# Two matrix streams of a graph kernel: table load, weights, Gram rows and last store in another order

**Profiler page.** One profiled execution on the slowest core, in us unless ns is written; L12 is line 12 of the kernel. 1 busy time (PEld: TensorE's weight loads), 2 busy tenths in 40 slices (PEclk: granted clock), 3 DMA queues, 4 the chain that ended last, 5 costly groups with the idle time before them and its releaser, 6 DMA issues.

```text
span 131.4 us, 2219 instructions
## 1 busy us (share of the span) xinstructions
PE 128.0 (97%) x777; PEld 114.0 (87%) x777; DVE 95.4 (73%) x173; ACT 90.0 (69%) x168; POOL 54.4 (41%) x57
## 2 busy tenths in 40 slices
PE   7999999999999999999999999999999999999991
PEld 2999978888899889988998899889988998899881
DVE  0496997892777977887688768876987598759701
ACT  0909998998666866776677667666766676677640
POOL 2005985895356036503650365037403740374000
PEclk9999999999999999999999999999999999999999
DMA  4998142242000000000000000000000000000044
GB/s 140 299 385 293 29 80 56 42 82 40 0 5 0 0 0 0 0 0 0 0 0 0 0 0 0 5 0 0 0 0 0 0 0 0 0 5 0 0 160 160
DMA packets 7462, 5.85 MB, mean 45 GB/s; under 512 B 4640, under 2 KB 5664, under 8 KB 7456
## 3 DMA queue, kind: packets, MB, share of 16 engines
q1 hardware_dynamic: 7168, 5.38, 13.3%
q10 hardware_dynamic: 288, 0.39, 0.9%
HBM read 3.67 MB, written 1.05 MB: 36 GB/s over the span
## 4 chain that ended last, share of the span: by engine, by line
PE 97%; DVE 0%; issue 0%; DVEq 0%
PE bank L714 43%; PE bank L655 20%; PE bank L662 10%; PE bank L609 6%; PE bank L647 5%; PE bank L615 5%; PE bank L622 3%; PE bank L745 2%; PE bank L725 1%; PE bank L641 1%; PE bank L629 1%; DVE x_sb L594 0%; DVEq L593 0%
## 5 line engine op out<-in xcount | busy, mean ns | idle before, releaser
L221 POOL TENSOR_TENSOR p_mid<-p_hi,p_neg_lo 128x512 fp32r<-128x512 f32 x28 | 36.3, 1297 | 51.1 <-DVE p_neg_lo L522 51.1
L714 PE MATMUL bank<-near,proj_hi 128*128 128x512 f32 x124 | 38.5, 392 | 0.0
L714 PE MATMUL bank<-near,proj_lo 128*128 128x512 f32 x124 | 38.2, 389 | 0.0
L522 DVE SCALAR_TENSOR_TENSOR p_neg_lo<-p_hi,p_up 128x512 fp32r<-128x512 f32 x28 | 19.4, 693 | 15.4 <-ACT p_hi L350 14.7
L350 ACT ACTIVATE p_hi<-p_up 128x512 fp32r<-128x512 f32 x28 | 17.7, 633 | 16.4 <-DVE p_up L515 16.4
L714 PEld LDWEIGHTS bank<-near,proj_lo 128*128 128x128 f32 x124 | 23.3, 188 | 5.0
L714 PEld LDWEIGHTS bank<-near,proj_hi 128*128 128x128 f32 x124 | 22.8, 188 | 4.3
L359 ACT CAST proj_hi<-xyz_sb 128x512 fp32r<-128x512 f32 x28 | 17.2, 620 | 8.7 <-DVE xyz_sb L530 8.7
L515 DVE SCALAR_TENSOR_TENSOR p_up<-bank,p_slope 128x512 f32<-128x512 f32 x28 | 19.2, 686 | 3.2 <-ACT p_slope L346 3.2
L655 PE MATMUL bank<-w_neg_lo,p_neg_lo 128*128 128x256 f32 x112 | 21.4, 283 | 0.0
L655 PE MATMUL bank<-w_hi,p_hi 128*128 128x256 f32 x112 | 21.4, 283 | 0.0
(11 more groups left out here) (62 smaller groups left out, 115.5 us busy)
## 6 DMA issues: line engine op xcount, KB each, us to landing
xyz_sb<-in_ctx_dram SPq DMA_DIRECT2D x6, 256.0 KB, 6.9
x_sb<-in_x_dram SPq DMA_DIRECT2D x2, 512.0 KB, 6.1
out_dram<-x_sb SPq DMA_DIRECT2D x3, 256.0 KB, 2.0
w_sb<-in_fside_BxSxS_dram SPq DMA_DIRECT2D x2, 256.0 KB, 6.8
xyz_sb<-in_ctx_dram ACTq DMA_DIRECT2D x1, 256.0 KB, 3.9
out_dram<-x_sb SPq DMA_DIRECT2D x2, 128.0 KB, 1.7
xyz_sb<-in_ctx_dram SPq DMA_DIRECT2D x1, 128.0 KB, 2.2
xyz_sb<-in_ctx_dram ACTq DMA_DIRECT2D x1, 128.0 KB, 2.2
```

Source lines behind the costliest of these rows:

```text
L221: nc.gpsimd.tensor_tensor(p_mid[b][:, t, :], p_hi[b][:, t, :].bitcast(F32), p_neg_lo[b][:, t, :].bitcast(F32), ALU.add).then_inc(p_mid_rea ...
L522: nc.vector.scalar_tensor_tensor(out=p_neg_lo[b][:, t, :], in0=p_hi[b][:, t, :].bitcast(F32), scalar=UP, in1=p_up[b][:, t, :], op0=ALU.mul ...
L714: mm = nc.tensor.matmul(points[b][o][:, :], part[:, m, rows(o)], near[b][:, m, :], start=False, stop=(h == 1 and part is proj_lo[b] and i ...
```

**Starting point.**

| what | us |
|---|---|
| time before, median of 3 (lowest, highest) | 134.0 (133.42, 134.13) |
| the profiled execution's own time | 133.22 |
| its span | 131.4 |
| TensorE busy | 128.0 (97%) |
| VectorE / ScalarE / GpSimd busy | 95.4 / 90.0 / 54.4 |
| share of the chain that ended last on TensorE | 97% |
| longest idle time that TensorE's weight loads had, waiting for an xyz tile | 0.8 |
| ScalarE's function table load, starting at 3.28 | 1.28 |
| granted TensorE clock, share of full | 1.00 |

**Computes.**

```python
def layer(xyz, points, w_center, w_neighbor):      # xyz (2,512,512), points (2,256,512), w (2,256,256)
    sq = jnp.sum(xyz * xyz, axis=1)
    d2 = sq[:, :, None] + sq[:, None, :] - 2.0 * jnp.einsum('bdn,bdm->bnm', xyz, xyz)
    _, idx = jax.lax.top_k(-d2, 8)                  # 8 nearest of 512 points
    for i in range(NUM_BLOCKS):
        shortcut = points
        p = leaky_relu(points, 0.01)
        g = take_neighbours(p, idx)
        c = jnp.einsum('oi,bin->bon', w_center[i], p)
        gn = jnp.einsum('oi,bikn->bokn', w_neighbor[i], g)
        points = (c + gn.sum(axis=2)) / 9.0 + shortcut
    return points
# reference(): two such layers, the same xyz and the same weights for center and neighbour
```

**Patch.** ScalarE makes the constant `taken_bias` itself, right after it has issued its two loads, and waits for that result; it used to be a GpSimd memset. The loads of the weights are issued ahead of those of x. ScalarE makes the four scaled weight tiles (`high`, `ninth`) right after the split of xyz, ahead of everything on the norms, and GpSimd makes `w_neg_lo` ahead of `gram_less`. On TensorE row 0 of the wide Gram is taken with all its parts before row 1, and the norms are spread after the hi part of row 0 instead of after hi and neg_lo. The transposes of batch 0's keys come one diagonal tile sooner; for batch 1, row 0 of the Gram is taken ahead of row 2's block, and its norms are spread in the middle of row 0. The last store's second half is made in two pieces of 128 columns, stored by SyncE's and by ScalarE's queue.

```diff
--- before.py
+++ after.py
@@ -104,7 +104,7 @@
         mid_ps = [bank[6], bank[7]]
 
         diag_ps = [bank[5], bank[2]]
-        right_ps = [[bank[6][:, 0:3 * P], bank[0][:, 0:2 * P], bank[0][:, 3 * P:4 * P]],
+        right_ps = [[bank[6][:, 0:3 * P], bank[0][:, 0:2 * P], bank[3][:, 3 * P:4 * P]],
                     [bank[3][:, 0:3 * P], bank[1][:, 0:2 * P], bank[0][:, 2 * P:3 * P]]]
         right_mid_ps = [bank[7][:, 0:3 * P], bank[1][:, 2 * P:4 * P]]
         norm_row_ps = [bank[4], bank[7]]
@@ -123,6 +123,7 @@
         x_loaded = sems("x_loaded", B)
         out_stored = sem("out_stored")
         consts_ready = sem("consts_ready")
+        bias_ready = sem("bias_ready")
         diag_done = sems("diag_done", B)
         xyz_hi_ready = sem("xyz_hi_ready")
         xyz_neg_lo_ready = sem("xyz_neg_lo_ready")
@@ -174,7 +175,7 @@
         block = ctx.enter_context(nc.Block())
 
 
-        RIGHT_ORDER = (2, 0, 1)
+        RIGHT_ORDER = ((2, 0, 1), (0, 2, 1))
 
         def rows(r):
             return slice(r * P, (r + 1) * P)
@@ -193,10 +194,10 @@
             sp.dma_start(xyz_sb[0][:, 0, 0:N // 2], xyz_tiles[0, 0, :, 0:N // 2]).then_inc(first_loaded, 16)
             for t in (1, 3):
                 sp.dma_start(xyz_sb[0][:, t, :], xyz_tiles[0, t]).then_inc(xyz_loaded[0][t], 16)
+            for s in range(W_COUNT):
+                sp.dma_start(w_sb[:, s, :, :], wT[s].rearrange("(t q) o -> q t o", q=P)).then_inc(w_loaded, 16)
             for b in range(B):
                 sp.dma_start(x_sb[b][:, :, :], x[b].rearrange("(t q) n -> q t n", q=P)).then_inc(x_loaded[b], 16)
-            for s in range(W_COUNT):
-                sp.dma_start(w_sb[:, s, :, :], wT[s].rearrange("(t q) o -> q t o", q=P)).then_inc(w_loaded, 16)
             for t in range(DT):
                 sp.dma_start(xyz_sb[1][:, t, :], xyz_tiles[1, t]).then_inc(xyz_loaded[1][t], 16)
 
@@ -208,10 +209,12 @@
             for b, t in ((0, 0), (0, 1), (1, 0)):
                 sp.wait_ge(out_copied[b], t + 1)
                 sp.dma_start(out[b, rows(t), :], x_sb[b][:, t, :]).then_inc(out_stored, 16)
-            for k, columns in enumerate(parts_of_last):
-                sp.wait_ge(last_copied[k], 1)
-                sp.dma_start(out[1, rows(1), columns], x_sb[1][:, 1, columns]).then_inc(out_stored, 16)
-            sp.wait_ge(out_stored, 16 * (B * CT + 1))
+            sp.wait_ge(last_copied[0], 1)
+            sp.dma_start(out[1, rows(1), parts_of_last[0]], x_sb[1][:, 1, parts_of_last[0]]).then_inc(out_stored, 16)
+
+            sp.wait_ge(last_copied[1], 1)
+            sp.dma_start(out[1, rows(1), rows(2)], x_sb[1][:, 1, rows(2)]).then_inc(out_stored, 16)
+            sp.wait_ge(out_stored, 16 * (B * CT + 2))
 
         @block.gpsimd
         def _(pool):
@@ -246,11 +249,15 @@
                                             ident[:, :], ALU.add).then_inc(near_ready[b], 1)
 
             nc.gpsimd.memset(ident[:, :], 0.0).then_inc(consts_ready, 1)
-            nc.gpsimd.memset(taken_bias[:, :], TAKEN_BIAS).then_inc(consts_ready, 1)
-            pool.wait_ge(consts_ready, 2)
+            pool.wait_ge(consts_ready, 1)
             nc.gpsimd.affine_select(out=ident[:, :], in_=ident[:, :], compare_op=ALU.not_equal, fill=1.0,
                                     base=0, pattern=[[-1, P]], channel_multiplier=1).then_inc(consts_ready, 1)
 
+            pool.wait_ge(w_hi_ready, W_COUNT)
+            for s in range(W_COUNT):
+                pool.wait_ge(w_ninth_ready, s + 1)
+                nc.gpsimd.tensor_tensor(w_neg_lo[:, s, :, :], w_hi[:, s, :, :].bitcast(F32), w_ninth[:, s, :, :],
+                                        ALU.subtract).then_inc(w_neg_lo_ready, 1)
             for r in range(2):
                 columns = slice((r + 1) * P, N)
                 pool.wait_ge(norm_row_copied[0], 1)
@@ -262,11 +269,6 @@
             first_p(1)
             late_keys(1)
             add_self(0)
-            pool.wait_ge(w_hi_ready, W_COUNT)
-            pool.wait_ge(w_ninth_ready, W_COUNT)
-            for s in range(W_COUNT):
-                nc.gpsimd.tensor_tensor(w_neg_lo[:, s, :, :], w_hi[:, s, :, :].bitcast(F32), w_ninth[:, s, :, :],
-                                        ALU.subtract).then_inc(w_neg_lo_ready, 1)
             pool.wait_ge(w_hi_eps_ready, W_COUNT)
             pool.wait_ge(w_neg_lo_ready, W_COUNT)
             for s in range(W_COUNT):
@@ -325,7 +327,7 @@
                                          bias=neg_half_norm[:, b, r:r + 1]).then_inc(late_gram_ready[b], 1)
 
             def late_right(b):
-                act.wait_ge(right_done[b], RIGHT_ORDER.index(2) + 1)
+                act.wait_ge(right_done[b], RIGHT_ORDER[b].index(2) + 1)
                 nc.scalar.activation(late_gram[:, b, 2, :], right_ps[b][2], ACT.Identity,
                                      bias=neg_half_norm[:, b, 2:3]).then_inc(late_gram_ready[b], 1)
 
@@ -385,39 +387,41 @@
             xyz_tiles = xyz.rearrange("b (t q) n -> b t q n", q=P)
             act.dma_start(xyz_sb[0][:, 0, N // 2:N], xyz_tiles[0, 0, :, N // 2:N]).then_inc(xyz_loaded[0][0], 16)
             act.dma_start(xyz_sb[0][:, 2, :], xyz_tiles[0, 2]).then_inc(xyz_loaded[0][2], 16)
+
+            nc.scalar.mul(taken_bias[:, :], nc.const_aps.tensor(1.0, [P, 1], F32), TAKEN_BIAS).then_inc(bias_ready, 1)
+            act.wait_ge(bias_ready, 1)
             act.wait_ge(first_loaded, 16)
             for t in range(DT):
                 act.wait_ge(xyz_loaded[0][t], 16)
                 nc.scalar.mul(xyz_hi[t], xyz_sb[0][:, t, :], SHRINK / ROOT_UP).then_inc(xyz_hi_ready, 1)
+            act.wait_ge(w_loaded, 16 * W_COUNT)
+            high(0)
+            high(1)
+            ninth(0)
+            ninth(1)
             late_grams(0)
+            late_right(0)
+            copy_norm_row(0)
             scale_gram(0)
-            copy_norm_row(0)
+            first_parts(0, 0)
             scale_gram(1)
-            late_right(0)
-            first_parts(0, 0)
             first_parts(0, 1)
-            act.wait_ge(w_loaded, 16 * W_COUNT)
-            ninth(0)
             copy_keyT(0, 1)
             first_parts(1, 0)
             copy_keyT(0, 2)
             first_parts(1, 1)
             copy_keyT(0, 3)
-            high(0)
-            high(1)
-            late_grams(1)
-            copy_norm_row(1)
-            late_right(1)
-            act.wait_ge(consts_ready, 3)
-            make_near(0, 0)
-            make_near(0, 1)
-            make_near(0, 2)
-            ninth(1)
-            make_near(0, 3)
-            copy_keyT(1, 1)
             act.wait_ge(w_hi_ready, W_COUNT)
             for s in range(W_COUNT):
                 nc.scalar.mul(w_hi_eps[:, s, :, :], w_hi[:, s, :, :].bitcast(F32), EPS).then_inc(w_hi_eps_ready, 1)
+            late_grams(1)
+            copy_norm_row(1)
+            make_near(0, 0)
+            late_right(1)
+            make_near(0, 1)
+            make_near(0, 2)
+            copy_keyT(1, 1)
+            make_near(0, 3)
             copy_keyT(1, 2)
             copy_keyT(1, 3)
             first_split_hi(0, 0)
@@ -441,11 +445,13 @@
                 nc.scalar.copy(x_sb[b][:, t, :], points[b][t][:, :]).then_inc(out_copied[b], 1)
             act.wait_ge(last_mixed[0], 1)
             nc.scalar.copy(x_sb[1][:, 1, parts_of_last[0]], last_ps[0]).then_inc(last_copied[0], 1)
+            act.wait_ge(last_copied[1], 2)
+            act.dma_start(out[1, rows(1), rows(3)], x_sb[1][:, 1, rows(3)]).then_inc(out_stored, 16)
 
         @block.vector
         def _(dve):
             def half_norms(b):
-                dve.wait_ge(consts_ready, 3)
+                dve.wait_ge(consts_ready, 2)
                 dve.wait_ge(diag_done[b], 1)
                 for r in range(NT):
                     nc.vector.scalar_tensor_tensor(
@@ -467,7 +473,7 @@
                     key(b, r, rows(r), diag_ps[b][:, rows(r)]).then_inc(diag_keys_made[b], 1)
 
             def right_keys(b, r):
-                dve.wait_ge(right_done[b], RIGHT_ORDER.index(r) + 1)
+                dve.wait_ge(right_done[b], RIGHT_ORDER[b].index(r) + 1)
                 key(b, r, slice((r + 1) * P, N), right_ps[b][r]).then_inc(keys_made[b], 1)
 
             def split_xyz(t):
@@ -484,7 +490,7 @@
 
             def wide_keys(r):
                 columns = slice((r + 1) * P, N)
-                dve.wait_ge(right_done[0], RIGHT_ORDER.index(r) + 1)
+                dve.wait_ge(right_done[0], RIGHT_ORDER[0].index(r) + 1)
                 dve.wait_ge(gram_less_ready, r + 1)
                 nc.vector.scalar_tensor_tensor(
                     out=keys[0][:, r, columns], in0=right_mid_ps[r], scalar=-UP, in1=gram_less[:, r, columns],
@@ -545,15 +551,15 @@
                 join(1, 1, s)
                 split_lo(1, 0, s)
 
-
-            for t in range(DT - 1):
-                split_xyz(t)
+            split_xyz(0)
             mid_xyz(0)
+            split_xyz(1)
             mid_xyz(1)
-            split_xyz(DT - 1)
```

(31 more changed lines are left out.)

**Effect.** The kernel now needs 1.1% more time.

| | before | changed |
|---|---|---|
| median, us | 133.88 (133.36 to 134.13, 6 runs) | 135.21 (134.69 to 135.49, 6 runs) |
| ratio to before | | 1.0106, 95% interval 1.0077 to 1.0134 |
| profiled execution's own time and span | 133.22, 131.4 | 135.38, 133.6 |
| TensorE's share of the chain that ended last | 97% | 83% |

The change makes the kernel 1.3 us slower, clear of the noise. The time lies in the range of the prediction, 1.0 us above the 134.2 us that it gave. It is still the same time within 2%, but the forecast spoke of no real difference, and the loss is a real one.

What follows compares the result with a forecast made beforehand. The prediction took TensorE to bound the kernel, with 97% of the chain its own work. Two waits and a tail saving, 134.0 + 0.3 + 0.3 - 0.3, were given as about 134.2 us, range 133.1 to 135.4.

Steps and rivals of the forecast that it cites:

- TensorE is bound, no matmul goes, so nothing can be won in the middle: TensorE, Gram stage through all steps: no gap and no matmul removed, so gain only from the first xyz wait or tail.
- The transposes of row 1 come 0.9 us sooner and wait 0.3 us: TensorE, transposes of keys row 1: start moves from 15.52 to 14.6, keys finished at 15.1, a wait of 0.3 us.
- The spread of batch 1's norms comes at about 18.4 us, the half norms at 18.94, which is another 0.3 us: TensorE, batch 1's norms: spread moves from 19.6 to about 18.4, half norms complete only at 18.94, another 0.3 us.
- GpSimd is free at 11.5 us, so w_neg_lo ahead of gram_less makes no key later: GpSimd: 2.51 us of w_neg_lo go ahead of gram_less; free at about 11.5, so the keys come no sooner.
- The tail saves 0.1 to 0.3 us: Last store: two adds of 128 columns and 64 KB instead of 128 KB may save 0.1 to 0.3 us.
- The table load was on ScalarE, for which TensorE did not wait: ScalarE: the table load of 1.28 us that moves ahead sat where TensorE was not waiting for it.
- The sum: Whole kernel: 134.0 + 0.3 + 0.3 - 0.3 gives about 134.2 us, no real difference; chance of the same 0.46.
- The way to 133.1: Sooner norms and table load pull VectorE's keys ahead about 1 us, no waits, tail saves 0.3; chance of faster 0.24.
- The way to 135.5: Weights land late and hold up ScalarE's norm work, both waits grow, about 135.5 us; chance of slower 0.30.

**Why the range held the time and the loss was underrated.**

**The main cause.** The kernel is bound by TensorE's fixed order of work, and the new order comes to the transposes of batch 0's keys and to the spread of batch 1's norms before VectorE has made those keys and half norms. With only this later part of the order changed (these transposes one diagonal tile sooner, batch 1's Gram row 0 ahead of row 2's block, its norms spread in the middle of row 0), and the programs of the other engines and all loads as before, the kernel took 135.05 us, 1.0083 (1.0053 to 1.0113) of before. With that order put back in the changed kernel, the second projection back in front of the transposes of batch 1's keys as well, and all the rest of the change kept, it took 134.18 us, 1.0030 (1.0004 to 1.0056), against 135.21 for the whole change. So the order carries 1.0 to 1.1 of the 1.3 us, whether it is added or taken away.

**Where the time stands in the trace of the changed kernel.** TensorE waits 0.30 us in front of the transposes of keys row 0, 0.68 in front of those of row 1, and 0.28 in front of the spread of batch 1's norms, 1.26 us together. From the end of batch 0's diagonal tiles to the end of the span it takes 125.14 us, and 123.72 before, 1.42 us more. Of the 0.16 us that the waits leave, 0.11 stand in the wide Gram, which takes 4.95 us in its new order and 4.84 before.

**Point by point.**

- *TensorE is bound, no matmul goes, so nothing can be won in the middle.* Right. 97% of the chain was TensorE, and the waits that were put into it were paid: from the first mixing to the end of the span it takes 101.59 us, and 101.63 before, so nothing later gave them back.
- *The transposes of row 1 come 0.9 us sooner and wait 0.3 us.* The mechanism was right and the size too small. The wait was 0.68 us in the changed kernel, and already 0.53 with the order alone. In the latter TensorE was there 6.95 us after the end of the diagonal tiles, the keys were ready at 7.33, and the transposes started 0.15 us later. The forecast had 15.1 for the keys and 14.6 for TensorE, which leaves 0.5, and yet put 0.3 into the sum.
- *The spread of batch 1's norms comes at about 18.4 us, the half norms at 18.94, which is another 0.3 us.* The mechanism was right. The difference of these two times is 0.5, and again 0.3 went into the sum. It was 0.28 us in the changed kernel and 0.41 with the order alone. That 0.3 came near is in part luck: the waits ahead of it were longer than forecast, and TensorE came later to this one.
- *GpSimd is free at 11.5 us, so w_neg_lo ahead of gram_less makes no key later.* Wrong. ScalarE's scaled weights let w_neg_lo start at 9.81, it took 2.99 us in place of 2.51, and gram_less began at 12.77. Counted from the end of the diagonal tiles, gram_less began 0.52 us later than before (4.31 against 3.79), and keys row 1 came 0.5 us later (7.91 against 7.41). This opened a wait that the forecast did not have, 0.30 us at row 0, and made the one at row 1 0.68 instead of 0.50. With w_neg_lo alone put back behind the batch's other work on GpSimd the trace behind the diagonal tiles was 0.56 us shorter, but the median, 134.95 us, only 0.26 below the changed kernel, with overlapping intervals. So its size is not settled; it is the smaller part.
- *The tail saves 0.1 to 0.3 us.* Wrong, it saved nothing. From the last add to the end it is 2.54 us, and 2.55 before. The two adds of 128 columns together take 0.49 us in place of 0.42, and a store of 64 KB took 1.6 us in place of 1.7 for 128 KB. The Trainium skill, "DMA: Bandwidth & Descriptors", section "Anatomy of one DMA — SWDGE (gpsimd) path", puts a fixed cost of about 2 us for setup and completion on a transfer that goes by way of GpSimd. These two went by way of SyncE and ScalarE and took less, 1.6 and 1.7 us in all, but here too most of it is fixed: half the bytes took only 0.1 us off.
- *The table load was on ScalarE, for which TensorE did not wait.* Right for the old order: with the early table load and the weights ahead of x alone the kernel took 133.69 us, 1.0000 (0.9970 to 1.0030). In the new order it matters: with the table load put back behind the first tiles the kernel took 135.75 us, because the norms are spread sooner and TensorE waited 0.85 us for the half norms of batch 0.
- *The sum.* 134.0 + 0.3 + 0.3 - 0.3 is 134.3, not 134.2. The terms should have been 0.30 + 0.68 + 0.28 for the waits, 0.16 for the rest and nothing for the tail. The failed steps are the size of the wait at row 1, the missing wait at row 0 (w_neg_lo), and the credit for the tail; together they turned a real loss of 1.06% into "no real difference".
- *The way to 133.1: the sooner norms pull VectorE's keys ahead by about 1 us.* It did not come. With w_neg_lo put back, so that GpSimd was free, keys row 1 came only 0.08 us sooner (7.33 us after the diagonal tiles, 7.41 before): gram_less then began at 12.35, when ScalarE's scaled Gram of row 0 was there, 3.73 us after the diagonal tiles and 3.79 before.
- *The way to 135.5: the weights land late and hold up ScalarE's work on the norms.* Its time is the nearest to the measured 135.21, but by another way. ScalarE waited only 0.29 us for the weights, and its first work on the norms began 1.63 us after the end of the diagonal tiles, 2.13 before.

**What the first tiles have to do with it.** The two traces differ by 0.78 us before the end of batch 0's diagonal tiles, which looks like a cost of the new loads. Single traces can't show that: in nine traces this point lies between 7.23 and 8.78 us, and both ends are from kernels with the weights ahead of x. The kernel with only the loads and the table load changed had the earliest, and its median is that of the kernel before. A smaller cost is not excluded: with w_neg_lo put back the median is 1.16 us above before and the trace behind this point only 0.86.

**What stays open.** 0.36 us (1.0004 to 1.0056) remain with the whole late order undone. Its trace behind the diagonal tiles is 0.20 us longer than before: 0.10 us as a wait at the transposes of row 1, and 0.10 in the wide Gram (4.94 us against 4.84). The share of w_neg_lo, of the wide Gram's order, of VectorE's new order and of the last store was not measured apart.

**What to carry to other kernels.**

When one engine runs without a gap, moving its work forward wins no time on it and uses up the slack of its operands. Write down for each moved instruction when its operand is finished and when the engine now arrives, both counted from the same event, and add the time between the two. Waits in one chain hide each other: with the three of them taken out, a fourth one of 0.57 us appeared that the changed kernel had not shown, so undo a reordering wholly before another cause is blamed. Two single traces may differ by a load that landed late; cut the span at an event behind the loads and compare what follows.

**What the runs showed of the hardware.**

VectorE instructions with both inputs in SBUF took longer while GpSimd read SBUF. The third term of the split of xyz (p_mid, 128x512, from p_hi and p_neg_lo in SBUF) took 0.69 us alone, 1.77 us in the changed kernel, where w_neg_lo had begun 0.06 us before it, and two of them took 3.27 us in place of 1.29 in the kernel before with only the weights' loads, their scaling and w_neg_lo moved ahead. The rows of the changed kernel:

```profile
8.43 0.69 DVE L487 SCALAR_TENSOR_TENSOR p_mid<-p_hi,p_neg_lo 128x512 fp32r<-128x512 f32 x1
...
9.87 1.77 DVE L487 SCALAR_TENSOR_TENSOR p_mid<-p_hi,p_neg_lo 128x512 fp32r<-128x512 f32 x1
```

The half norms, with one input in PSUM and one in SBUF, did not: the one that began at 10.15 in the kernel before with the weights' work moved ahead, with w_neg_lo running from 10.10, took 0.29 us, as it does alone. The Trainium skill, "SBUF — State Buffer", section "Who interferes with whom", says that a VectorE instruction with two SBUF inputs contends with a GpSimd instruction that reads SBUF, and that the one that issues second blocks until the first is finished. The trace agrees in size: 1.77 us is the 0.69 of the instruction and 1.08 more, less than one w_neg_lo tile (half of 2.99 us). GpSimd paid too, 2.99 us in place of 2.51.

The first instruction behind the four xyz tiles of batch 0 began at 7.23 to 8.78 us in nine traces, one of each kernel, a spread of 1.5 us and more than the whole effect that was studied.
